# A two-stage transformer kernel on one core: the last four normalised batches made by VectorE in attention steps 2, 6, 10 and 14 and turned in steps 5, 9, 13 and 17

**Profiler page.** One profiled execution on the slowest core, in us unless ns is written; L12 is line 12 of the kernel. 1 busy time (PEld: TensorE's weight loads), 2 busy tenths in 40 slices (PEclk: granted clock), 3 DMA queues, 4 the chain that ended last, 5 costly groups with the idle time before them and its releaser, 6 DMA issues.

```text
span 300.3 us, 8112 instructions
## 1 busy us (share of the span) xinstructions
PE 275.2 (92%) x2916; PEld 157.6 (53%) x2916; DVE 244.7 (81%) x611; ACT 183.7 (61%) x298; POOL 181.3 (60%) x344
## 2 busy tenths in 40 slices
PE   8799999978978978988999999988899999999995
PEld 7255445434444544645565666655555455555444
DVE  2868999997998999778899898998986786776443
ACT  4366778766866667766888788876667312333330
POOL 5812875998799456966897888862455444322400
PEclk9889999999999999999999999999999999999999
DMA  7980000241142002434445545450000011011112
GB/s 212 308 187 13 1 1 2 73 108 38 32 130 55 0 7 66 129 88 106 121 106 132 133 118 147 104 135 19 7 7 2 0 36 35 2 35 36 35 38 70
DMA packets 26232, 21.57 MB, mean 72 GB/s; under 512 B 4400, under 2 KB 25552, under 8 KB 25936
## 3 DMA queue, kind: packets, MB, share of 16 engines
q1 hardware_dynamic: 25616, 20.11, 25.0%
q10 hardware_dynamic: 576, 0.94, 1.0%
HBM read 4.26 MB, written 2.10 MB: 21 GB/s over the span
## 4 chain that ended last, share of the span: by engine, by line
PE 51%; POOL 18%; DVE 11%; issue 10%; DMA 5%; ACT 2%; SPq 2%; ACTq 0%; POOLq 0%; DVEq 0%
PE psum L280 45%; POOL xn_tile L1175 4%; DVE mx L954 3%; POOL rstd L1172 2%; DMA q_st<-m_T 2%; DMA w_early<-early 1%; DVE hid L898 1%; POOL sq L1158 1%; POOL rstd L1097 1%; PE psum L492 1%; DMA q_st<-q_part 1%; DVE ms L843 1%; PE psum L648 1%; POOL q_rest L1107 1%; POOL k_rest L1117 1%
## 5 line engine op out<-in xcount | busy, mean ns | idle before, releaser
L954 DVE TENSOR_REDUCE mx<-psum 128x8 f32<-128x1024 f32 x64 | 76.3, 1212 | 9.4 <-PE psum L280 8.7
L786 ACT ACTIVATE probs<-psum 128x1024 f32<-128x1024 f32 x64 | 64.6, 1023 | 8.5 <-PE psum L280 4.8
L280 PE MATMUL psum<-w_early,h0T 128*128 128x512 f32 x128 | 69.6, 630 | 0.0
L819 ACT ACTIVATE g_act<-psum,w_late 128x512 f32<-128x512 f32 x32 | 22.0, 687 | 42.9 <-PE psum L280 42.7
L280 PE MATMUL psum<-probs,v_pad 128*32 128x128 f32 x1024 | 41.2, 279 | 1.2 <-ACT probs L786 1.1
L280 PE MATMUL psum<-h2T,w_late 128*128 128x512 f32 x64 | 30.1, 596 | 0.0
L280 PEld LDWEIGHTS psum<-probs,v_pad 128*32 128x32 f32 x1024 | 24.1, 109 | 10.0 <-ACT probs L786 2.8
L280 PE MATMUL psum<-g_act,w_late 128*128 128x512 f32 (+1 forms) x72 | 28.8, 545 | 0.0
L763 ACT ACTIVATE hrnd<-hid,qscale 128x512 f32<-128x512 f32 x32 | 23.1, 722 | 8.7 <-DVE qscale L922 8.2
L898 DVE SCALAR_TENSOR_TENSOR hid<-psum,rstd,gate 128x512 f32<-128x512 f32 x32 | 25.0, 781 | 4.1 <-issue 1.6
L750 ACT ACTIVATE gate<-psum,rstd 128x512 f32<-128x512 f32 x32 | 22.0, 689 | 9.0 <-PE psum L280 8.3
(11 more groups left out here) (129 smaller groups left out, 552.6 us busy)
## 6 DMA issues: line engine op xcount, KB each, us to landing
q_st<-q_part SPq DMA_DIRECT2D x48, 128.0 KB
k_st<-k_part SPq DMA_DIRECT2D x48, 128.0 KB, 2.4
x_tok<-x SPq DMA_DIRECT2D x8, 256.0 KB, 7.9
out<-out_t SPq DMA_DIRECT2D x7, 256.0 KB, 2.2
w_late<-late SPq DMA_DIRECT2D x1, 1159.5 KB, 7.7
w_early<-early ACTq DMA_DIRECT2D x3, 256.0 KB, 4.7
k_st<-k_st SPq DMA_DIRECT2D x4, 128.0 KB, 4.4
q_st<-q_st SPq DMA_DIRECT2D x4, 128.0 KB
```

Source lines behind the costliest of these rows:

```text
L280: return nc.tensor.matmul(o, w, m, start=start, stop=stop, skip_group_check=shares)
L786: nc.scalar.activation(probs[:, n % 3, :, :, :].rearrange("p f j q -> p (f j q)"), psum[:, pair[0]:pair[1] + 1, :].rearrange("p a b -> p ( ...
L819: nc.scalar.activation(g_act[:, f, :], bank(F1_BANKS[(FC * g + f) % 3]), ACT.Gelu_apprx_tanh, bias=wl("b_f1")[:, f:f + 1]).then_inc(c_gelu ...
L954: v.tensor_reduce(mx[:, c % 2, :, r, :], psum[:, pair[0]:pair[1] + 1, :].rearrange("p f (j k) -> p f j k", j=4), X_AXIS, ALU.max, negate=T ...
```

**Old kernel.**

| | before |
|---|---|
| median of 3 runs | 305.85 us |
| lowest and highest | 301.45 and 306.02 us |
| the profiled execution | 302.06 us |
| its span | 300.3 us, mean granted clock 0.994 |
| PE busy | 275.2 us (92%) |
| DVE busy | 244.7 us (81%) |
| ACT busy | 183.7 us (61%) |
| POOL busy | 181.3 us (60%) |

**Computes.**

```python
# stage one, per batch
h = x * ((cond @ norm_w.T + 1)[:, None, :] * rsqrt(mean(x*x) + 1e-6))
val, gate = split(h @ up_w.T)                  # 2 x 512
h = val * gelu(gate)
x = act_quant(h) @ weight_quant(down_w).T + x
# stage two, per batch
h = layernorm(x) * g1[:, None, :] + b1[:, None, :]
q, k, v = split(h @ W_qkv.T + b_qkv)           # 16 heads of 8
o = softmax(q @ k.T / sqrt(8)) @ v
x = x + (o @ W_o.T + b_o) * a1[:, None, :]
h = layernorm(x) * g2[:, None, :] + b2[:, None, :]
return x + (gelu_tanh(h @ W_f1.T + b_f1) @ W_f2.T + b_f2) * a2[:, None, :]
```

**Change tried.** The table of steps at which batches 28 to 31 are turned goes from 3, 4, 5, 6 to 5, 9, 13, 17. VectorE made them at the end of its steps 2, 3, 4, 5, one step ahead of the turning; it now makes them at the end of its steps 2, 6, 10, 14, three steps ahead. The order of the shared bank follows from the same table. The operations are the same.

```diff
-LATE_LN_AT = {3: B - 4, 4: B - 3, 5: B - 2, 6: B - 1}
+LATE_LN_AT = {5: B - 4, 9: B - 3, 13: B - 2, 17: B - 1}
@@ VectorE, end of attention(b)
-                if b in range(2, 2 + GRP):
-                    late_normalized(LATE_LN + b - 2)
+                if b + 3 in LATE_LN_AT:
+                    late_normalized(LATE_LN_AT[b + 3])
```

**Outcome.** Change in run time: -1.1%.

| | before | after |
|---|---|---|
| median | 305.26 us (22 runs) | 301.73 us (22 runs) |
| lowest and highest | 300.41 and 308.61 us | 297.14 and 305.41 us |
| ratio | | 0.9886, 95% interval 0.9854 to 0.9918 |
| profiled execution, span, clock | 302.06, 300.3 us, 0.994 | 302.36, 300.6 us, 0.987 |

The kernel became 3.5 us (1.1%) faster by the ratio, which leaves out the executions more than 1.5% above the fastest of the same kernel, those of after being mostly the ones with the lower granted clocks. The profiled execution of after is a slower one than its median and shows a lower clock, so its span must not be read against that of before; its steps can be.

What follows compares the result with a forecast made beforehand. TensorE's chain was taken to set the pace: 4.47 us of late-batch cost go, 2.72 us come back, so 1.75 us off the 305.85 us median gives 304.1 us. Range 299.4 to 305.6 us, mostly the runs' spread shifted.

Steps and rivals of the forecast that it cites:

- Late batches in steps 3 to 6: Attention: these steps take 18.00 us, the next four without late batches 13.53 us, so 4.47 us go.
- A late batch costs a short step 0.68 us: Step 5 against step 9, less 0.49 us of waiting; four times 0.68, or 2.72 us, come back.
- VectorE's operation fits into steps 6, 10 and 14: VectorE's making of late batches moves into these attention steps and should fit ahead of the next scores.
- The sum of 1.75 us: Stretch of attention: 4.47 us go and 2.72 us come back, so it is 1.75 us shorter.
- The later stages shift by the same: Stages after attention: TensorE's chain sets the pace on both sides, so they should shift by the same 1.75 us.
- The way to the other side: Steps 3, 4, 6 can't shrink because of stacking DMAs; steps 9, 13, 17 grow 0.68 us each: 2.0 us more, 307.9 us.

Runs made afterwards that it cites:

- second profile of the changed kernel: Profile of the changed kernel run once more with no edit, beside the kernel before: 301.11 us median, ratio 0.9887 (0.9836 to 0.9938).
- second profile of before: Profile of the kernel before run once more with no edit, compared with itself: 303.08 us median, ratio 0.9953 (0.9903 to 1.0003).

**Why the prediction held, and which term was off.**

The forecast was 1.75 us less, 304.1 us, within 299.4 to 305.6 us. Measured were 3.5 us less by the ratio (0.9886, interval 0.9854 to 0.9918) and a median of 301.73 us, inside the range. The direction and the mechanism were right. At equal granted clock, 0.986 and above, the kernels lie 2.1 to 2.45 us apart, 0.35 to 0.7 more than forecast; the rest of the 3.5 us had no term. That the range held says little, as it was mostly the spread of the runs and holds the median of the kernel before too (305.26 us).

**The main cause: TensorE no longer waits for the late batches, because they are made three steps before they are turned.** In the profile of the kernel before, TensorE stands idle for `xn_tile` 0.50, 0.88, 0.49 and 1.06 us, 2.9 us in all (timeline of TensorE, before):

```profile
124.46 0.33 PE L551 MATMUL psum<-w_first,xn_tile 128*128 128x128 f32 x1 [0.50 <-DVE xn_tile L946]
...
129.27 0.33 PE L551 MATMUL psum<-w_first,xn_tile 128*128 128x128 f32 x1 [0.88 <-DVE xn_tile L946]
...
133.69 0.33 PE L551 MATMUL psum<-w_first,xn_tile 128*128 128x128 f32 x1 [0.49 <-DVE xn_tile L946]
...
138.01 0.33 PE L551 MATMUL psum<-w_first,xn_tile 128*128 128x128 f32 x1 [1.06 <-DVE xn_tile L946]
```

In both profiles of the changed kernel it waits for none of them. Turning in the short steps (those without a projection of q, k or v) but making the batch one step ahead brings 2.20 us of waiting back, and attention from the end of step 2 to the end of step 18 takes 58.81 us, against 58.97 before and 57.15 with the change. Keeping the lead and turning in four consecutive steps, three of them long (with a projection), keeps the whole gain (56.03 us for the same stretch).

**Late batches in steps 3 to 6 cost 4.47 us against the next four steps.** The forecast took this off and left one ready batch in step 5, 14.21 us for the four steps. It held: with the change they take 14.17 us in one profile and 14.93 in the other, 3.83 and 3.07 us less than before. The 14.93 contain a wait of 0.69 us in step 4 for the DMA of the maxima.

**A late batch costs a short step 0.68 us.** It was 0.75 us (3.34 against 2.59 us in step 9). The forecast took the idle 0.49 us off the whole of a short step with a late batch, 3.76 us, which leaves 3.27; the step came to 3.35. The idea that a short step is a good place was not the forecast's, and it is not borne out: a long step takes a ready batch for 0.41 us (4.01 against 3.60 us). The same matmuls of a step, scores that wait for an exponential, show the difference, first in step 9 of the changed kernel, then in step 7 with the late batches in consecutive steps:

```profile
149.86 0.40 PE L280 MATMUL psum<-k_st,q_st 64*128 64x128 bf16 x8 [0.34 <-ACT probs L786]
143.84 0.40 PE L280 MATMUL psum<-k_st,q_st 64*128 64x128 bf16 x8
```

The turning takes 0.41 us of TensorE's time in both. In the short step ScalarE's copy of the turned batch (0.46 us) also delays that exponential, and the scores wait another 0.34 us; in the long step 1.13 us of projection stand ahead of them, and they have nothing to wait for.

**VectorE's operation fits into steps 6, 10 and 14.** Held: it took 0.34 us there in both profiles, and nobody waited for it.

**The sum of 1.75 us.** From the end of step 2 to the end of step 18 the second profile of the changed kernel is 1.82 us shorter than the first of before. That it lies so near the forecast is partly luck. The late batches in steps 9, 13 and 17 cost 2.5 us there and not the forecast's 2.0, and step 16 grew by 0.22 us. Steps 10, 14 and 18, behind the short ones, gave 0.72 us back, for which the sum had no term. Half of that is chance: step 14 took 4.10 us before, since its scores waited 0.41 us for a DMA, but 3.74 in a second profile of before and 3.62 with the change. Nor is the wait a constant: in that second profile GpSimd's operation began first, the one of VectorE took 1.04 us in place of 0.34, and steps 3 to 6 took 18.69 us in place of 18.00. Against it the stretch to step 18 is 2.47 us shorter.

**The later stages shift by the same.** Held within half a microsecond. To the end of step 29, the last whose end these copies mark, the second profile of the changed kernel is 2.11 and 2.10 us shorter than the two of before, and from there to the end of the span the two profiles of each kernel take 78.9 to 79.2 us.

**The clock, and what is left of the 3.5 us.** The forecast shifted the spread of the runs and gave the clock no term. Over all executions with a known clock the mean spans lie 3.06 us apart, and the mean granted clocks are 0.9864 before and 0.9881 after. By the spans of the kernel before at two levels (300.6 us near 0.993, 303.8 us near 0.982) this is an estimated 0.5 us. Below a clock of 0.984 the kernels lie 3.0 us apart and not 2.1 to 2.45, with nine executions of the changed kernel, and why is open. No run shows that the change causes a better clock. The kernel before, compared with itself, gave 0.9953 (0.9903 to 1.0003), 1.4 us from nothing, so the last microsecond of the 3.5 lies within what such a comparison can be off by.

**The way to the other side,** that steps 3, 4 and 6 can't shrink because the stacking DMAs of queries and keys land no earlier: it did not take place. The three steps went from 4.43, 4.80 and 5.01 us to 3.60, 3.60 and 3.62 in one profile. In the other, step 4 was 4.36 us, but the DMA that TensorE waited for there was that of the transposed maxima.

The Trainium skill, "SBUF — State Buffer", section "Who interferes with whom", says that a `tensor_scalar` of VectorE in a two-port mode and a GpSimd operation exclude each other, and that whoever issues first keeps the ports to its end. The traces agree that the operation is held up beside one of GpSimd: 1.04 and 1.21 us, against 0.34 us. The starts in the profile fit the order in the case of 1.04 us, where GpSimd began 0.08 us ahead. In the case of 1.21 us they don't, as VectorE begins 0.09 us ahead of GpSimd (123.89 and 123.98 us) and yet ends after it; with the same 0.09 us it took 0.34 us in another execution.

**What to carry to other kernels.**

When an engine that sets the pace waits for a small operation queued behind long ones on another engine, issue that operation earlier; here three steps ahead removed the wait (two were not tried), that was the whole gain, and the choice of the step in which it is used added nothing. For the use, look for a slot in which other work covers what the operation delays (the projection in a long step), not for the shortest step, and ask what the short step's brevity was already running into, here a DMA that must land in time for the step after next. A difference of 1% over runs whose clock varies is best read twice: step by step in two profiles of each kernel, and in spans at the same granted clock.

**What the runs showed of the hardware.**

- A `tensor_scalar` of 128x128 fp32 on VectorE took 0.34 us, and 1.04 or 1.21 us beside a `tensor_tensor` of 128x512 on GpSimd; the same program shows both from one execution to the next. GpSimd's took 1.13 or 1.14 us where VectorE's was short, and 1.04 us where it was long.
- The granted clock of single executions of one program ranged from 0.976 to 1.0, and the span with it: 306.6 and 306.3 us at 0.976, 299.3 us at 1.0 for the kernel before.
- In two of seven profiles the mean granted clock of the first 30 us was 0.83 in place of 0.94, and step 2 ended 2.7 to 3.0 us later. In one the clock fell to 1.2 GHz for some 3.4 us, 1.5 us after a gap of 1.14 us in which TensorE stood idle, and that cost its step 1.56 us; the same gap in the other profiles brought none.
